# Experts' output product with the tokens on the partitions of the result

## What was changed

The output product swaps its operands: a block of 128 tokens of the hidden layer is stationary, and the 256 columns of the second weights move. Its result has the tokens on the partitions and the channels along the row, in one bank of PSUM for each of GT = 3 blocks of tokens. b2 now lies along the row and is loaded as a row repeated on all 128 partitions. VectorE adds it as it reads PSUM, ScalarE takes the Gelu in place in SBUF with one instruction of 128x768, and VectorE scales and adds to the residual with one instruction of 128x768. The transposes are gone.

```diff
-        b2 = sb("b2", [P, NX, CH])
+        b2 = sb("b2", [P, NX, D])
-        eo = sb("eo", [P, 2, CH, GRP])
+        eo = sb("eo", [P, 2, GT, D])
...
-                        sp.dma_start(b2[:, n, :], k.b2[bass.ds(x, 1), :].rearrange("o (j p) -> p (o j)", p=P)).then_inc(b_landed, 16)
+                        sp.dma_start(b2[:, n, :], k.b2[bass.ds(x, 1), :].to_broadcast([P, D])).then_inc(b_landed, 16)
...
                 def output(n, i, s, m):
                     u = unit(n, i, s)
                     if m == 0:
-                        wait(pe, o_act, CH * (u - 1))
+                        wait(pe, o_biased, u - 1)
...
-                    for o in range(CH):
-                        col = slice(None), m, slice(o * P, (o + 1) * P)
-                        last = split_product(nc, banks[:, O_BANK + 2 * s + o, 0:GRP], (w[0][col], w[1][col]),
-                                             (hid_hi[:, m % RING, :], hid_lo[:, m % RING, :]), m == 0, m == HM - 1)
+                    for t in range(GT):
+                        row = slice(None), m % RING, slice(t * P, (t + 1) * P)
+                        last = split_product(nc, banks[:, O_BANK + GT * s + t, 0:D], (hid_hi[row], hid_lo[row]),
+                                             (w[0][:, m, :], w[1][:, m, :]), m == 0, m == HM - 1)
                     last.then_inc(hid_used, 1)
-
-                def transpose(n, i, s):
-                    u = unit(n, i, s)
-                    pe.wait_ge(o_act, CH * (u + 1))
-                    wait(pe, added, u)
-                    for t in range(GT):
-                        for o in range(CH):
-                            last = nc.tensor.transpose(banks[:, T_BANK + t // 2, (t % 2) * D + o * P:(t % 2) * D + (o + 1) * P],
-                                                       eo[:, s, o, t * P:(t + 1) * P], k.ident[:, :])
-                    last.then_inc(tr_done, 1)
...
                 def output(n, i, s):
                     u = unit(n, i, s)
-                    act.wait_ge(hid_used, HM * (u + 1))
-                    wait(act, tr_done, u - 1)
-                    for o in range(CH):
-                        nc.scalar.activation(eo[:, s, o, :], banks[:, O_BANK + 2 * s + o, 0:GRP], ACT.Gelu,
-                                             bias=b2[:, n, o:o + 1]).then_inc(o_act, 1)
+                    act.wait_ge(o_biased, u + 1)
+                    nc.scalar.activation(eo[:, s, :, :], eo[:, s, :, :], ACT.Gelu).then_inc(o_act, 1)
...
+                def bias(n, i, s):
+
+                    u = unit(n, i, s)
+                    waits = [(hid_used, HM * (u + 1)), (added, u - 1)]
+                    wait_apart(dve, k.spare, *waits)
+                    nc.vector.tensor_tensor(eo[:, s, :, :], banks[:, O_BANK + GT * s:O_BANK + GT * (s + 1), 0:D],
+                                            b2[:, n, :].unsqueeze(1).to_broadcast([P, GT, D]), ALU.add).then_inc(o_biased, 1)
...
-                    for t0, t1 in ((0, 2), (2, GT)):
-                        rows = k.resid[:, bass.ds(g * GT + t0, t1 - t0), :].rearrange("p t d -> p (t d)")
-                        to = rows if e < TOPK - 1 else out_w[:, s, t0:t1, :].rearrange("p t d -> p (t d)")
-                        last = nc.vector.scalar_tensor_tensor(to, banks[:, T_BANK + t0 // 2, 0:(t1 - t0) * D], k.mix[:, n:n + 1], rows,
-                                                              ALU.mult, ALU.add)
-                    last.then_inc(added, 1)
-
+                    rows = k.resid[:, bass.ds(g * GT, GT), :].rearrange("p t d -> p (t d)")
+                    to = rows if e < TOPK - 1 else out_w[:, s, :, :].rearrange("p t d -> p (t d)")
+                    nc.vector.scalar_tensor_tensor(to, eo[:, s, :, :].rearrange("p t d -> p (t d)"), k.mix[:, n:n + 1], rows,
+                                                   ALU.mult, ALU.add).then_inc(added, 1)
...
+                dve.wait_ge(b_landed, 16 * 2 * NX)
                 for x in units(dve):
                     for m in range(HM):
                         split(*x, m)
+                        if m == 2 and before(*x):
+                            bias(*before(*x))
                         if m == 6 and before(*x):
                             add(*before(*x))
+                bias(*LAST)
                 add(*LAST)
```

More of the change, by code:

```diff
@@ L2010, in experts @@
     ctx, sb, sem = stage(k, "moe")
-    H_BANK, O_BANK, T_BANK = 0, 2, 6
+    H_BANK, O_BANK = 0, 2
     NX = B * TOPK
@@ L2035, in experts @@
             sem("h_done"), sem("h_act"), sem("hid_hi_ready"), sem("hid_ready"), sem("hid_used"))
-        o_act, tr_done, added = sem("o_act"), sem("tr_done"), sem("added")
+        o_biased, o_act, added = sem("o_biased"), sem("o_act"), sem("added")
         stored = [sem("stored0"), sem("stored1")]
@@ L2175, in _ @@
                             output(*before(*x), m - LAG + HM)
-                        if m == 5 and before(*x):
-                            transpose(*before(*x))
                 for m in range(HM - LAG, HM):
                     output(*LAST, m)
-                transpose(*LAST)
             @block.scalar
@@ L2236, in add @@
                     e = n % TOPK
-                    waits = [(tr_done, u + 1), (added, u)]
+                    waits = [(o_act, u + 1), (added, u)]
                     if e == TOPK - 1:
```

## What the kernel has to compute

```python
def _L1_ffn_ref(x, attn_w, attn_b, gate_w, gate_b, w1, b1, w2, b2):
    ...
    h = jax.nn.gelu(jnp.einsum('bsd,edh->ebsh', x, w1) + b1[:, None, None, :], approximate=False)
    eo = jax.nn.gelu(jnp.einsum('ebsh,eho->ebso', h, w2) + b2[:, None, None, :], approximate=False)
    return jnp.einsum('ebso,be->bso', eo, g)
```

## Where the time went without the edit

| what | value |
|---|---|
| median of three runs | 1485.5 us |
| the profiled execution | 1483.27 us |
| its span in the profile | 1481.7 us |
| TensorE matmuls (PE), busy, share of the span | 1336.4 us, 90% |
| VectorE (DVE) | 993.2 us, 67% |
| ScalarE (ACT) | 726.7 us, 49% |
| GpSimd (POOL) | 369.2 us, 25% |
| all matmuls and transposes of the kernel | 10314 |
| each of the six groups of split products in the experts | 384 matmuls, 336 to 344 ns each |
| the experts' first matmul starts at | 1056.12 us |

### One profiled run, no edit

The page is one execution under the profiler, slowest core; times in us unless marked ns, Lnnn a source line. Parts: engine busy times, 40 slices in busy tenths (PEclk is TensorE's granted clock), DMA queues, the critical chain, the costliest instruction groups (busy, mean ns, idle before and its releaser), DMA issues. The chain is left out here.

```text
span 1481.7 us, 31695 instructions
## 1 busy us (share of the span) xinstructions
PE 1336.4 (90%) x10314; PEld 1201.1 (81%) x10314; DVE 993.2 (67%) x2274; ACT 726.7 (49%) x1956; POOL 369.2 (25%) x523
## 2 busy tenths in 40 slices
PE   3987989998799769989999899997599999999998
PEld 3986767776689659976668799995599999999998
DVE  5554988999699664457741588885466666566654
ACT  4454877887555325556531466662333333333332
POOL 2000222222121165002200455552112223123110
PEclk7897999999889879999999999998799999999999
DMA  7998787787211046024600000000400100200000
GB/s 220 280 344 273 239 251 249 259 272 255 64 54 54 11 163 188 8 69 112 164 7 0 5 0 1 2 0 1 115 1 0 57 23 21 79 1 0 12 22 32
DMA packets 100546, 144.84 MB, mean 98 GB/s; under 512 B 15194, under 2 KB 86170, under 8 KB 98914
## 3 DMA queue, kind: packets, MB, share of 16 engines
q1 hardware_dynamic: 88546, 105.64, 22.2%
q0 software_dynamic: 11904, 37.97, 9.2%
HBM read 97.71 MB, written 44.48 MB: 96 GB/s over the span
## 5 line engine op out<-in xcount | busy, mean ns | idle before, releaser
L2188 ACT ACTIVATE moe_hid<-banks,moe_b 128x384 f32<-128x384 f32 x192 | 111.6, 582 | 268.5 <-PE banks L121 268.5
L2229 DVE CAST moe_hid_hi<-moe_hid 128x384 fp32r<-128x384 f32 x192 | 104.7, 545 | 150.6 <-ACT moe_hid L2188 149.0
L778 ACT ACTIVATE na_probs<-banks,na_neg_max 96x252 f32<-96x252 f32 x384 | 174.5, 461 | 46.9 <-DVE na_neg_max L715 40.5
L715 DVE TENSOR_REDUCE na_neg_max<-banks 96x2 f32<-96x504 f32 x192 | 125.7, 670 | 25.1 <-PE banks L642 25.1
L119 PE MATMUL banks<-moe_y_hi,moe_w_hi 128*128 128x384 f32 x384 | 132.0, 344 | 10.9 <-DVE moe_w_lo L2253 10.4
L2231 DVE TENSOR_TENSOR moe_hid_lo<-moe_hid,moe_hid_hi 128x384 fp32r<-128x384 f32 x192 | 130.9, 682 | 6.7
L119 PE MATMUL banks<-moe_hid_hi,moe_w_hi 128*128 128x384 f32 x384 | 130.2, 339 | 0.0
L120 PE MATMUL banks<-moe_y_lo,moe_w_hi 128*128 128x384 f32 x384 | 129.8, 338 | 0.0
L121 PE MATMUL banks<-moe_y_hi,moe_w_lo 128*128 128x384 f32 x384 | 129.7, 338 | 0.0
L121 PE MATMUL banks<-moe_hid_hi,moe_w_lo 128*128 128x384 f32 x384 | 129.3, 337 | 0.0
L120 PE MATMUL banks<-moe_hid_lo,moe_w_hi 128*128 128x384 f32 x384 | 129.2, 336 | 0.0
(11 more groups left out here) (300 smaller groups left out, 3358.5 us busy)
## 6 DMA issues: line engine op xcount, KB each, us to landing
na_k<-k_parts SPq DMA_DIRECT2D x24, 672.0 KB, 7.9
k_w<-k_parts POOLq DMA_DIRECT2D x48, 288.0 KB, 6.9
na_v_w<-v_pad SPq DMA_DIRECT2D x96, 126.0 KB
q_parts<-qkv_qk SPq DMA_DIRECT2D x24, 384.0 KB, 3.6
k_parts<-qkv_qk SPq DMA_DIRECT2D x24, 384.0 KB, 4.1
na_q<-q_parts SPq DMA_DIRECT2D x24, 384.0 KB, 6.7
moe_raw_w<-in_w SPq DMA_DIRECT2D x8, 1024.0 KB
na_k<-k_parts POOLq DMA_DIRECT2D x12, 672.0 KB, 6.4
```

Of the source, the lines that this page charges most:

```text
L715: nc.vector.tensor_reduce(neg_max[:, c, 2 * p:2 * p + 2], banks[0:QT, S_BANK + p, 0:2 * KEYS].rearrange("p (e m) -> p e m", e=2), axis=AX. ...
L778: nc.scalar.activation(probs[:, p % 2, e, :], banks[0:QT, S_BANK + p, e * KEYS:(e + 1) * KEYS], ACT.Exp, bias=neg_max[:, c, h:h + 1], accu ...
L2188: nc.scalar.activation(hid[:, m % RAW, :], banks[:, H_BANK + m % 2, 0:GRP], ACT.Gelu, bias=b1[:, n, m:m + 1]).then_inc(h_act, 1)
L2229: nc.vector.tensor_copy(hid_hi[:, m % RING, :], hid[:, m % RAW, :]).then_inc(hid_hi_ready, 1)
```

## Timing with the edit

The kernel now needs 0.52% less time.

The changed kernel takes 1475.02 us against 1482.38 us for the kernel before (medians of 20 runs each; the 1485.5 us told above was the median of the first three). The ratio is 0.9948, 95% interval 0.9933 to 0.9963, so 0.52% faster, or 7.7 us of 1482.38 us (5.5 to 9.9 us by the interval); the two medians are 7.4 us apart.

What follows compares the result with a forecast made beforehand. The prediction took TensorE to bound the experts. A gain of 16.3 us from the removed transposes less 6.6 us for the smaller matmuls left 9.7 us, from 1485.5 to 1476 us, with a range of 1469 to 1482 us.

Steps and rivals of the forecast that it cites:

- The transposes: Six TensorE transposes removed from each expert unit: 1.1% of the span, some 16.3 us gained, 0.68 us for each of 24 units.
- The smaller matmuls: In each unit's output product, 72 matmuls of 256 columns replace 48 of 384: 0.27 us more, 6.6 us in 24 units.
- Stationary activations and VectorE's added work: In the experts' units, VectorE's extra addition of 768 elements, estimated at 1.1 us a unit, should stay hidden.
- The strongest way to the other side: In the experts, late-loaded stationary activations or added VectorE work make TensorE wait some 0.8 us a unit, giving about 1495 us.
- The end of the kernel: After the last unit, transposes (0.66 us or somewhat more) and addition from PSUM exchanged for a bias addition before Gelu: about even.
- Faster by over 0.5%: Outcome for the whole kernel's time, given a chance of 0.67.

## Looking back

### Why the prediction was right, and where its terms were off

**The main cause.** The kernel became faster because TensorE, which sets the pace of the experts, no longer makes the six transposes of each unit. Taking the transposes alone out of the kernel before brought it from 1481.67 to 1465.64 us (ratio 0.9906, 0.9873 to 0.994) and a unit, the 384 tokens of one group for one expert, from 17.395 to 16.787 us. (That kernel leaves out work that the result needs.) Cutting the output product into 72 matmuls of 256 columns instead of 48 of 384 gives some of that back: with the transposes put back into the changed kernel a unit took 17.683 us, 0.288 us more than before the change. The changed kernel's units take 17.022 us, so 0.373 us less, 9.0 us in 24 units. The whole kernel gained 7.7 us by the ratio (0.52%, 5.5 to 9.9 us by its interval); the medians of 20 runs are 1482.38 and 1475.02 us. Another handover of the work between the engines is not the cause: with the transposes back and the new handover kept, the kernel took 1494.59 us, ratio 1.0092 (1.006 to 1.0125).

**The transposes, forecast as a gain of 16.3 us.** The term came from their 1.1% share of the chain. The trace gives 0.608 us a unit when they are taken out of the kernel before and 0.661 us when they are put back into the changed one, 14.6 and 15.9 us in 24 units. The mechanism holds. The size was 0.4 to 1.7 us too large.

**The smaller matmuls, forecast as a cost of 6.6 us.** The forecast put 173.3 ns on a start-to-start distance of 384 columns and 119.3 ns on one of 256. The cut alone costs 0.288 us a unit between the two kernels with transposes and 0.235 us between the two without, 6.9 and 5.6 us in all. In the changed kernel's trace the two distances are 175 and 120 ns. The columns are the same in number, 18432 a unit, so at 2.4 GHz the streaming itself is the same by this sum; what grows is the remainder of each matmul, 173.3 - 384 / 2.4 = 13.3 ns and 119.3 - 256 / 2.4 = 12.6 ns, which a unit now pays 24 times more. The Trainium skill ("TensorE: Matmul & The Clock Gate", section "Wait — 56ns, not 53.3ns?") has the same form, the columns at the array's clock plus a fixed part that shows only at 2.4 GHz, with about 2.5 ns for it, measured there with bfloat16 matmuls. This trace agrees with the form, not with that size: 13 to 15 ns at 2.4 GHz, and nothing at 1.2 GHz, where the distances are 320 and 213 ns, the columns alone.

**Stationary activations and VectorE's added work, forecast to stay hidden.** They did. The bias addition takes 0.95 us (1.1 us were estimated), and over 290 us of the changed kernel TensorE was busy for 290.00 us. From the experts' first matmul on, the one wait for another engine that its trace lists for TensorE is 1.3 us at the start of the stage. The strongest way to the other side, TensorE waiting some 0.8 us a unit, did not come about.

**The end of the kernel, forecast about even.** It was: from the start of the last matmul of the output product to the end of the span it took 6.7 us before (1474.99 to 1481.7 us) and takes 6.4 us (1462.93 to 1469.3 us).

**What the sum left out.** The biases' loads were not in it. b2 as a row repeated on 128 partitions is 128 KB a load, and ScalarE waits for all biases before its first Gelu. In the two profiles with these repeated rows it waited 1.22 and 2.13 us for them, in the two with the old loads of 1 KB not at all and 0.16 us; with b1 loaded first and waited for alone, the wait was gone. Besides, TensorE's clock stayed at 0.50 for 9.4 us after the first matmul of the experts in the changed kernel's profile and for 3.1 us in that of the kernel before. Together the two cost 3.0 us in the profiled execution, some 2.3 us of it by the clock (an estimate from the distances of 320 and 175 ns). With the wait gone the clock still stayed at 0.50 for 6.1 us. Nor could the wait have kept it low at 3 us: until then TensorE's instructions are the same in both kernels, and the wait begins only later, 4 us after the first matmul. So a late clock is not set by the wait alone, and chance from one execution to another is the likely reading. It is not shown: the two profiles with the old bias loads rose early (3.0 and 3.1 us) and the three with the repeated rows late (6.1, 9.4 and 9.4 us), and five profiles are too few to tell this from chance. The Trainium skill ("TensorE: Matmul & The Clock Gate", section "What's actually happening") says that the same kernel shows different numbers of slow matmuls from run to run, by the phase of the clock gate when it starts, and lets the moment of the rise vary by half a microsecond either way. These profiles agree that it moves, but by over 6 us, and each is of another kernel. Whether a longer wait makes a clock that is late already later still (6.1 against 9.4 us) is open: each kernel has one profile.

**The total.** Forecast: 9.7 us less, from 1485.5 to 1476 us. Measured: 7.7 us less by the ratio, and 1475.02 us. The two terms together came to 9.0 us in the units, 0.7 us under the forecast, and 9.0 us lie within the interval of the measured gain (5.5 to 9.9 us). So the last 1.3 us are not attributed: the loss at the start of the stage has the right sign, but how much of it an ordinary execution has is not known, and the kernel without the wait for the biases gained no more than the changed one (ratio 0.9946, 0.9922 to 0.9971). The absolute time lies closer to the forecast than the gain does, and that is luck: 20 runs put the kernel before at 1482.38 us and not at 1485.5 us, 3.1 us lower, while the medians are 7.4 us apart and not 9.7 us. "Faster by over 0.5%" is met by the point, 0.52%, but the interval (0.37% to 0.67%) does not settle it.

### What to carry to other kernels

To drop a transpose by swapping the operands of a matmul, count first what the swap does to the number of matmuls: the columns that move may stay the same, but each matmul has a remainder of its own, here 13 to 15 ns, and the swap gave back 0.24 to 0.29 us of the 0.61 to 0.66 us that the transposes cost. Both can be read before the change, from start-to-start distances in the trace, best from a product of the new shape elsewhere in the same kernel. And when a small operand changes its layout, look at who waits for its load at the start of the stage: the part that is needed first can have its own semaphore and its own place at the head of the queue. Here that removed the wait from the profile, but no gain in the kernel's time was shown.

### What the runs showed of the hardware

- The remainder of a matmul with its weight load depends on the granted clock: at 1.00 the starts are 173 to 175 ns apart for 384 columns and 119 to 120 ns for 256, about 13 to 15 ns over the columns; at 0.50 they are 320 and 213 ns apart, and nothing is over.
- TensorE's clock rose 3.0, 3.1, 6.1, 9.4 and 9.4 us after the first matmul of the same stage in five profiles of five kernels, each time after 10.3 to 10.4 us of idleness.
- Code ahead of the changed stage, the same in all kernels here, ended anywhere between 1049.32 and 1056.14 us in five profiles. A difference of two spans is thus no measure of a change of 8 us; the length of the unit, read over 21 units, came out the same to 0.001 us in two kernels that share the same units (17.022 and 17.023 us, the changed kernel and the one with the bias loads apart).
